# Layer 1's softmax scale on GpSimd, and a new order of VectorE's work around it

## What was changed

The multiplication of a softmax tile by the reciprocal of its row sum and by cond moves from VectorE to GpSimd, at the head of GpSimd's slot; VectorE keeps the reciprocal. The low part of layer 1's keys moves from slot 25 to slot 26. VectorE's output sum (x2_out) moves from the end of its slot to a place ahead of the low part of the keys, the reciprocal and the output norm. The semaphore of the scaled tiles is signalled by GpSimd.

```diff
--- before.py
+++ after.py
@@ -55,6 +55,7 @@
 PROJ1 = (23,)
 Q1 = (24,)
 K1_SPLIT = (25,)
+K1_LO = (26,)
 V1_T = (27,)
 V1 = (28,)
 SCORE1 = (27, 1, QT)
@@ -227,12 +228,12 @@
 
         v_ms, v_qkn, v_headlo, v_max, v_shift, v_oy, v_o, v_x1 = map(
             sem, ["v_ms", "v_qkn", "v_headlo", "v_max", "v_shift", "v_oy", "v_o", "v_x1"])
-        v_q1, v_k1, v_k1lo, v_v1, v_score1, v_e1lo, v_norm1, v_x2 = map(
-            sem, ["v_q1", "v_k1", "v_k1lo", "v_v1", "v_score1", "v_e1lo", "v_norm1", "v_x2"])
+        v_q1, v_k1, v_k1lo, v_v1, v_score1, v_e1lo, v_x2 = map(
+            sem, ["v_q1", "v_k1", "v_k1lo", "v_v1", "v_score1", "v_e1lo", "v_x2"])
         v_recip1 = sem("v_recip1")
 
-        g_xhi, g_xlo, g_kgain, g_nt, g_y, g_olo, g_xn, g_x, g_pad0, g_pad = map(
-            sem, ["g_xhi", "g_xlo", "g_kgain", "g_nt", "g_y", "g_olo", "g_xn", "g_x", "g_pad0", "g_pad"])
+        g_xhi, g_xlo, g_kgain, g_nt, g_y, g_olo, g_xn, g_x, g_pad0, g_pad, g_norm1 = map(
+            sem, ["g_xhi", "g_xlo", "g_kgain", "g_nt", "g_y", "g_olo", "g_xn", "g_x", "g_pad0", "g_pad", "g_norm1"])
 
         block = ctx.enter_context(nc.Block())
 
@@ -411,7 +412,15 @@
                 pool.wait_ge(g_pad0, at(l, 1, 1))
                 g_.tensor_scalar(pad_bias[:], pad_bias[:], NEG, 0.0, ALU.mult, ALU.add).then_inc(g_pad, 1)
 
+            def norm1(l, q):
+
+                pool.wait_ge(v_recip1, at(l, 4, q + 1))
+                g_.tensor_scalar(e1[q][:], e1[q][:], sum1[:, q:q + 1], cond_T[:, l, q:q + 1],
+                                 ALU.mult, ALU.mult).then_inc(g_norm1, 1)
+
             for s in range(FIRST, LAST):
+                for l, q in due(s, *NORM1):
+                    norm1(l, q)
                 if s == GAINS:
                     gains()
                 if s == ONES:
@@ -547,7 +556,7 @@
 
             def exp1(l, q):
                 act.wait_ge(v_score1, at(l, 4, q + 1))
-                wait(act, v_norm1, at(l, 4, 0))
+                wait(act, g_norm1, at(l, 4, 0))
                 a.activation(e1[q][:], e1[q][:], ACT.Exp, scale=-1.0, bias=min1[:, q:q + 1],
                              accum_out=sum1[:, q:q + 1]).then_inc(a_e1, 1)
 
@@ -734,13 +743,10 @@
                 v.tensor_tensor(e1_lo[:, :, cols], ps_d[:].rearrange("p (t n) -> p t n", t=QT),
                                 f32(e1_hi[:, :, cols]), ALU.subtract).then_inc(v_e1lo, 1)
 
-            def norm1(l, q):
+            def recip1(l, q):
 
                 dve.wait_ge(a_e1, at(l, 4, q + 1))
                 v.reciprocal(sum1[:, q:q + 1], sum1[:, q:q + 1]).then_inc(v_recip1, 1)
-                dve.wait_ge(v_recip1, at(l, 4, q + 1))
-                v.tensor_scalar(e1[q][:], e1[q][:], sum1[:, q:q + 1], cond_T[:, l, q:q + 1],
-                                ALU.mult, ALU.mult).then_inc(v_norm1, 1)
 
             def x2_out(r, t):
                 dve.wait_ge(p_out1, at(r, 2, t + 1))
@@ -759,15 +765,18 @@
                     e1_lo_out(l, q)
                 for f, g in due(s, *HEADS_LO):
                     heads_lo(f, g)
+                for r, _k in due(s, *X2_OUT):
+                    for t in range(NT):
+                        x2_out(r, t)
+                for l, _k in due(s, *K1_LO):
+                    k1_lo(l)
                 for l, q in due(s, *NORM1):
-                    norm1(l, q)
+                    recip1(l, q)
                 for b, g in due_parts(s, O_NORM):
                     o_norm(b, g)
                 for l, _k in due(s, *Q1):
                     k1_mask(l)
                     q1_lo(l)
-                for l, _k in due(s, *K1_SPLIT):
-                    k1_lo(l)
                 for f, j in due(s, *QK_MEAN):
                     mean_squares(f, j)
                 for l, _k in due(s, *V1):
@@ -778,9 +787,6 @@
                     x1_out(l, t)
                 for f, j in due(s, *QK_SCALE):
                     qk_scale(f, j)
-                for r, _k in due(s, *X2_OUT):
-                    for t in range(NT):
-                        x2_out(r, t)
                 if s == WOUT_LO:
                     wout_lo_part()
                 if s in WO1:
@@ -939,7 +945,7 @@
 
             def e1_transposes(l, q):
                 ps = use("d", v_e1lo, at(l, 4, q + 1))
-                pe.wait_ge(v_norm1, at(l, 4, q + 1))
+                pe.wait_ge(g_norm1, at(l, 4, q + 1))
                 for t in range(QT):
                     ins = tr(ps[:, t * P:(t + 1) * P], e1[q][:, t * P:(t + 1) * P], ident)
                 ins.then_inc(p_eT, 1)
```

## What the kernel has to compute

```
layer 0:  xn = rms_norm(x) * (1 + scale) + shift        # scale, shift from cond
          q, k, v = xn @ W_qkv, 16 heads of 32; q, k = rms_norm per head
          o = softmax(q k^T / sqrt(32)) v
          x = x + o + o @ W_out
layer 1:  xt = x^T (512 x 256); q = xt Wq[1], k = xt Wk[1], v = xt Wv[1]   # 16 wide
          scores = q k^T / 4, masked over the keys with cond
          attn = softmax(scores) * cond (over the rows)  # 512 x 512
          x = x + (tile(attn v, 16) @ Wo)^T
```

## Where the time went without the edit

| | before |
|---|---|
| median of 3 runs (lowest to highest) | 542.73 us (542.07 to 543.51) |
| the profiled execution, its own time | 542.58 us |
| its span | 540.5 us |
| TensorE busy | 451.5 us (84%) |
| VectorE busy | 308.5 us (57%) |
| ScalarE busy | 289.4 us (54%) |
| GpSimd busy | 150.4 us (28%) |
| mean granted TensorE clock | 0.912 |

### One profiled run, no edit

The page is one execution under the profiler, slowest core; times in us unless marked ns, Lnnn a source line. Parts: engine busy times, 40 slices in busy tenths (PEclk is TensorE's granted clock), DMA queues, the critical chain, the costliest instruction groups (busy, mean ns, idle before and its releaser), DMA issues.

```text
span 540.5 us, 8857 instructions
## 1 busy us (share of the span) xinstructions
PE 451.5 (84%) x2877; PEld 320.3 (59%) x2877; DVE 308.5 (57%) x600; ACT 289.4 (54%) x646; POOL 150.4 (28%) x315
## 2 busy tenths in 40 slices
PE   5488688799988999889987998899889977976754
PEld 1266566487666776667665866677667644634431
DVE  0626258665558454865486547755685566546361
ACT  2536444476467547755675566655664555355330
POOL 2368343243423232323242323330331000100100
PEclk9689797899999899999998999999989977977955
DMA  7942823736632553345433463245324753111011
GB/s 306 262 62 88 224 59 99 244 81 165 205 70 60 156 160 116 99 125 163 144 98 85 152 175 95 65 124 180 93 53 119 224 144 90 31 56 43 1 39 39
DMA packets 39796, 64.77 MB, mean 120 GB/s; under 512 B 5172, under 2 KB 22848, under 8 KB 39752
## 3 DMA queue, kind: packets, MB, share of 16 engines
q1 hardware_dynamic: 39752, 64.22, 41.7%
HBM read 43.10 MB, written 20.97 MB: 119 GB/s over the span
## 4 chain that ended last, share of the span: by engine, by line
PE 49%; DVE 15%; issue 15%; SPq 5%; DMA 5%; POOL 5%; ACT 4%; DVEq 0%; ACTq 0%; POOLq 0%
PE ps_b L829 10%; PE ps_o L913 10%; PE ps_a L829 9%; PE ps_max L885 4%; PE ps_logit L899 3%; DVE maxima L674 3%; PE ps_d L923 3%; DMA qk_stack<-heads_dram 2%; PE ps_d L944 2%; DVE e L728 2%; DMA x_in<-in_x_dram 2%; SPq L260 2%; DVE e_lo L734 2%; DVE head_ms L654 2%; PE ps_c L938 1%
## 5 line engine op out<-in xcount | busy, mean ns | idle before, releaser
L674 DVE TENSOR_REDUCE maxima<-ps_max 128x2 f32<-128x512 f32 x128 | 88.3, 690 | 127.0 <-PE ps_max L885 126.7
L510 ACT ACTIVATE e<-ps_logit 128x512 f32<-128x512 f32 x128 | 76.1, 595 | 108.9 <-PE ps_logit L899 108.2
L405 POOL TENSOR_TENSOR o_lo<-o_n,o_hi 128x256 fp32r<-128x256 f32 x32 | 24.4, 763 | 215.1 <-ACT o_hi L524 215.1
L885 PEld LDWEIGHTS ps_max<-qk_stack 96*128 96x128 f32 x256 | 49.3, 198 | 24.3 <-issue 8.1
L885 PE MATMUL ps_max<-qk_stack 96*128 96x256 f32 x256 | 54.8, 297 | 10.7 <-DMA qk_stack<-heads_dram 10.7
L899 PE MATMUL ps_logit<-qk_stack 97*128 97x256 f32 x256 | 57.8, 309 | 5.3 <-ACT e L510 5.3
L829 PE MATMUL ps_a<-wqkv_hi,xn_hi 128*128 128x512 f32 x96 | 42.6, 443 | 7.0 <-issue 4.8
L899 PEld LDWEIGHTS ps_logit<-qk_stack 97*128 97x128 f32 x256 | 41.3, 199 | 9.8 <-ACT e L510 7.4
L944 PE MATMUL ps_d<-ident_r,e 128*128 128x128 f32 x128 | 23.5, 313 | 27.0 <-DVE e_lo L734 27.0
L829 PE MATMUL ps_b<-wqkv_hi,xn_hi 128*128 128x512 f32 x96 | 42.1, 438 | 0.0
L913 PE MATMUL ps_o<-e,v_all 128*32 128x256 f32 x512 | 40.2, 439 | 0.0
(11 more groups left out here) (139 smaller groups left out, 984.9 us busy)
## 6 DMA issues: line engine op xcount, KB each, us to landing
heads_dram<-heads_T SPq DMA_DIRECT2D x32, 512.0 KB, 4.1
qk_stack<-heads_dram SPq DMA_DIRECT2D x128, 128.0 KB, 3.9
qk_stack<-heads_dram SPq DMA_DIRECT2D x32, 256.0 KB, 3.5
x_in<-in_x_dram SPq DMA_DIRECT2D x8, 512.0 KB, 3.6
x<-in_x_dram SPq DMA_DIRECT2D x8, 512.0 KB, 3.6
out_dram<-x SPq DMA_DIRECT2D x8, 512.0 KB, 2.8
w_qkv_in<-in_L_cond_W_qkv_dram SPq DMA_DIRECT2D x4, 768.0 KB, 11.3
w_emb_in<-in_L_cond_W_emb_dram SPq DMA_DIRECT2D x4, 512.0 KB, 6.6
```

Source lines behind the costliest of these rows:

```text
L405: g_.tensor_tensor(o_lo[:, g], o_n[g % 2][:], f32(o_hi[:, g]), ALU.subtract).then_inc(g_olo, 1)
L510: a.activation(e[h % (2 * G)][:].rearrange("p t n -> p (t n)"), ps_logit[:], ACT.Exp).then_inc(a_e, 1)
L674: v.tensor_reduce(maxima[:, h // G, :, h % G], ps_max[h % 2][:].rearrange("p (t n) -> p t n", t=NT), AX.X, ALU.max).then_inc(v_max, 1)
L885: ins = mm(ps_max[h % 2][:, t * N:(t + 1) * N], q_stack[0:SHIFT_ROW, h, t * P:(t + 1) * P], k_stack[0:SHIFT_ROW, h, :], start=True, stop=True)
```

## A guess before measuring

With TensorE 84% busy, only its standing still, around layer 1 for VectorE, could be won. Terms of -6.6, +1.2 and at most -7.6 us gave -13 us, cut to -8 us: 534.7 us, range 528.5 to 540.8.

## Timing with the edit

The changed kernel takes 523.83 us (median of 4 runs, 521.74 to 526.15) against 543.12 us before (4 runs, 542.07 to 544.60). The profiled execution is the slowest of the four, 526.15 us, with a span of 524.1 us.

A forecast was written before the change was run, and what follows sets the result against it.

The forecast's parts named there:

- 60% of its own sum: Three terms around layer 1 gave -13 us in full; some 60% was taken, -8 us, for new waits on ScalarE and GpSimd.
- The scale: Softmax scale leaves VectorE, 0.546 us each; two of a batch's four precede its first low part: 7.6 us at most.
- The order: Output sum ahead of output norm on VectorE; layer 1's scores start without waiting in six middle batches, -6.6 us.
- The last batch: Keys' low part follows both sums there, so the scores start later than the old 513.91 us: +1.2 us.
- The danger: GpSimd waits for reciprocals ahead of Newton steps and low output parts: +10 us against -6 us kept, 547 us; slower 0.08.

## Afterwards

### Why the prediction was nearly right in its terms and wrong in its sum

The forecast was 534.7 us, 8 us faster; measured were 523.8 us, 19 us faster. **The gain is made of three parts of about 6 us: VectorE's new order, two of the four scales leaving VectorE, and the end of the half-speed stretches of TensorE in every second batch.** In the traces, from batch 1's first row maximum to the last (batches counted from 0), they are 5.5, 6.8 and 5.6 us. With VectorE's new order alone the time was 0.979 of the time before, with the scale alone on GpSimd 0.9855; their product, 0.965, is close to the whole change's 0.964. That match does not separate the parts, since some 4 us of half-speed stretches, net, went in each of these two kernels and the product counts them twice; the intervals of the two ratios, 0.5 and 0.8% either way, leave room for it.

- **The forecast took 60% of its own sum.** It had added up -13 us and cut it to -8, because transposes would next wait for ScalarE and the output product for GpSimd. That step failed: it named two waits and gave them no row. The transposes still wait for VectorE's low part (23.5 us), and no row has them wait for ScalarE. TensorE's waits for GpSimd's low output part were 0.4 us before and 0.5 us after, and the slots behind the second transpose (heads 9 to 15 of layer 0) take the same time in both kernels, to 0.01 us a batch. Nothing was given back.
- **The forecast had no term for TensorE's clock.** It held that only time in which TensorE stands still could be won. But TensorE's busy time itself fell by 7.3 us. In the kernel before the granted clock fell to 1.2 GHz for 3.4 us in batches 2, 4 and 6, 1.5 us each, and these stretches are gone; with the last overlapped batch, which also ran longer at 1.2 GHz, that is 5.6 us. The page before shows 0.912 as the mean granted clock, and one window of 8 us near the second transpose would have shown 0.79 in one batch and 1.00 in the next. The full sum of 13 us and these 5.6 us come to 18.6 us, for 19.3 us measured.
- **The scale: right.** Two of four scales of 0.546 us were counted per batch, 1.09 us; the interval that holds them shrank by 1.10 to 1.15 us in each of six batches, 6.8 us (7.6 were forecast, as seven batches were counted). With the last two of each four scaled on VectorE again the kernel took 524.06 us, no more than the whole change within the spread of its executions. GpSimd's 0.767 us (0.69 were forecast) held up no transpose.
- **The order: near in size, wrong in mechanism, and the size is partly luck.** The scores were to start without a wait, -6.6 us over six batches. The interval around them won 5.5 us, but TensorE still waits 6.1 us there, now for the low part of the keys, which follows both sums. Alone, the output sum's new place wins 1.15 us a batch in the middle batches, and the keys' new place 0.2 us; together they win 1.05 us, 4.2 us in four batches. The keys' move pays 1.4 us more in the first layer 1, where no output sum stands and VectorE's wait for ScalarE was what held the slots; the forecast did not count that.
- **The last batch: right at the scores, not at the end.** They start 7.87 us after the start of the projection instead of 6.49, +1.4 us for +1.2 forecast. At the end only 0.4 us of it is left. The last products ran at the higher clock, 0.66 us after against 1.19 us before for the first of them, which the forecast did not have either.
- **The danger did not come.** GpSimd was to stand in wait for reciprocals ahead of the Newton steps (its part of the next batch's head norms) and the low output parts, and the kernel to slow to 547 us. It does wait, 63.3 us in all, but in time that it had free: VectorE's waits for the Newton steps' result were 1.9 us before and 1.3 us after. The price of 10 us counts 0.7 us of scale and 0.7 us of wait once a batch; for the two slots a batch that it names, it would have been 20 us.

What stays open is what sets off a half-speed stretch (a dip). It is not a stall of 1.98 us ahead of the second transpose by itself: with the order alone that stall was unchanged in five batches and no dip was left in them, with the low part of the keys alone moved one was left, with the output sum alone two came elsewhere. But a long stall was there each time. In batches 2 to 6 of all these kernels each dip began between 0.2 us before and 2.1 us after the end of a stall of 1.70 or 1.98 us, and the two kernels whose longest stall there was 1.39 us, the changed one and the one with two scales on each engine, had none. That is a pattern of seven traces and not shown to be the cause. So the third part belongs to no one line of the diff, and a kernel that keeps such stalls may get dips back.

### What to carry to other kernels

Where a sum made from rows is cut "because the next wait will take over", name the wait and its row; if the slots behind the change hold no such wait, keep the sum. Of a repeated operation on an in-order engine only the pieces that stand ahead of the next thing awaited count: here two of four, and the other two may stay where they are. On a kernel bound by TensorE compare the granted clock of the same stretch from batch to batch: a stretch at half speed in some of them is time that may come free when a stall shrinks, and it may also come back elsewhere; a sum made from waits alone does not hold it.

### What the runs showed of the hardware

In the kernel before, the same stretch of work with the same stalls ahead of its transposes (1.98 and 1.14 us) ran at 2.4 GHz in batches 3 and 5 (counted from 0), and the granted clock fell to 1.2 GHz for 3.4 us in batches 2, 4 and 6, at 1.5 us each.

VectorE's multiply of two SBUF tensors took longer where GpSimd worked at the same time. Its median is 0.69 us. In the changed kernel it ran beside the scale (0.38 us of overlap), and beside GpSimd's multiply by the keys' gain and a Newton step:

```profile
280.17 0.77 POOL L418 TENSOR_SCALAR e<-e,sum,cond_T 128x512 f32<-128x512 f32 x1 [0.72 <-DVE sum L749]
...
280.56 0.92 DVE L673 TENSOR_TENSOR qk_raw<-qk_raw,head_y 128x512 f32<-128x512 f32 x1
...
269.21 1.28 POOL L390 TENSOR_TENSOR qk_raw<-qk_raw,gain_bc 128x512 f32<-128x512 f32 x1
...
269.70 1.34 DVE L673 TENSOR_TENSOR qk_raw<-qk_raw,head_y 128x512 f32<-128x512 f32 x1
```

It took 0.92 and 1.34 us there. The Trainium skill says, in "GPSIMD Engine Reference", section "Specifications", that GpSimd shares its interfaces to SBUF with VectorE, with contention for VectorE's instructions that have two SBUF inputs; the trace agrees, with 0.23 us lost beside the scale. It cost no time here: the interval that holds the third scale shrank by 5.6 us in all both with that scale on GpSimd and with it back on VectorE.
